# Attention statistics as a software pipeline: staging, scaling and combining of three different groups in one step, with two sets of PSUM banks

**Profile.** The page is one execution under the profiler, slowest core; times in us unless marked ns, Lnnn a source line. Parts: engine busy times, 40 slices in busy tenths (PEclk is TensorE's granted clock), DMA queues, the critical chain, the costliest instruction groups (busy, mean ns, idle before and its releaser), DMA issues. The chain is left out here.

```text
span 16497.1 us, 232669 instructions
## 1 busy us (share of the span) xinstructions
PE 12321.2 (75%) x80920; PEld 6844.9 (41%) x80920; DVE 9268.5 (56%) x14967; ACT 5536.9 (34%) x7926; POOL 8583.0 (52%) x8027
## 2 busy tenths in 40 slices
PE   5554358888882027777887888788879999999998
PEld 2553124444441015555555555555523333333333
DVE  4456877777774333333333333333337777777777
ACT  1112444444441000001111111100037777777776
POOL 0112420000001127777777777777727777777777
PEclk9999986666665568888998999888989999999999
DMA  4212433333334974445555555544430120210201
GB/s 91 48 28 51 93 67 57 58 58 58 57 58 124 206 166 126 123 126 146 141 139 147 141 137 142 141 125 125 121 68 21 22 48 21 49 23 19 52 21 31
DMA packets 1399386, 1433.29 MB, mean 87 GB/s; under 512 B 517616, under 2 KB 1143296, under 8 KB 1386304
## 3 DMA queue, kind: packets, MB, share of 16 engines
q1 hardware_dynamic: 1106560, 768.60, 22.1%
q0 software_dynamic: 221184, 604.27, 13.1%
q10 hardware_dynamic: 70976, 50.83, 1.0%
HBM read 1062.04 MB, written 277.23 MB: 81 GB/s over the span
## 5 line engine op out<-in xcount | busy, mean ns | idle before, releaser
L1486 POOL DMA_INDIRECT dc_g<-corners,dc_idx x4608 | 4385.2, 952 | 1367.1 <-issue 1323.2
L1584 PE MATMUL dc_ps<-ident,dc_s 128*128 128x128 f32 x20480 | 2698.3, 300 | 1028.4 <-DVE dc_s L1683 1028.2
L2156 POOL TENSOR_TENSOR df_sq<-df_sq 128x512 f32<-128x512 f32 x1920 | 2516.1, 1323 | 1208.0 <-ACT df_sq L2104 1163.9
L1584 PEld LDWEIGHTS dc_ps<-ident,dc_s 128*128 128x128 f32 x20480 | 2643.8, 215 | 1133.3 <-issue 776.7
L2251 DVE SCALAR_TENSOR_TENSOR df_pr<-df_pk,vecs,df_h 128x512 f32<-128x512 f32 x2880 | 2093.8, 742 | 609.0 <-PE df_pk L2045 348.4
L2104 ACT ACTIVATE df_sq<-df_pk,vecs 128x512 f32<-128x512 f32 x2880 | 1934.8, 685 | 965.4 <-DVE df_pr L2251 942.4
L1683 DVE TENSOR_TENSOR dc_s<-dc_g,dc_pt 128x2304 f32<-128x2304 f32 x512 | 1296.5, 2552 | 1510.5 <-DMA dc_g<-corners,dc_idx 1073.8
L1536 ACT ACTIVATE dc_st<-dc_ps 128x512 f32<-128x512 f32 x640 | 327.1, 609 | 4048.5 <-PE dc_ps L1584 4048.5
L761 POOL TENSOR_TENSOR at_md<-at_mt,at_own 64x512 bf16<-64x512 f32 x256 | 266.2, 1040 | 2560.7 <-DVE at_mt L975 2560.7
L2042 PE MATMUL df_pk<-df_t,df_wp 64*128 64x512 f32 x3840 | 1355.7, 641 | 203.4 <-ACT df_sq L2104 153.7
L948 DVE SCALAR_TENSOR_TENSOR at_x<-at_pq,hconst,at_x 128x256 f32<-128x256 f32 x2048 | 857.2, 470 | 515.6 <-PE at_pq L798 324.5
(11 more groups left out here) (295 smaller groups left out, 16713.9 us busy)
## 6 DMA issues: line engine op xcount, KB each, us to landing
df_h<-df_h SPq DMA_DIRECT2D x160, 512.0 KB, 7.1
dc_g<-corners,dc_idx POOLq DMA_INDIRECT x4608
corners<-dc_xt SPq DMA_DIRECT2D x90, 512.0 KB
at_a<-y SPq DMA_DIRECT2D x192, 192.0 KB
dc_cvx<-x SPq DMA_DIRECT2D x192, 192.0 KB, 4.9
dc_xp<-x SPq DMA_DIRECT2D x32, 1024.0 KB, 21.8
dc_raw<-x SPq DMA_DIRECT2D x224, 128.0 KB, 5.4
x<-dc_xo SPq DMA_DIRECT2D x224, 128.0 KB
```

Of the source, the lines that this page charges most:

```text
L1486: nc.gpsimd.indirect_dma_start(gt[:, r, k, :, :].rearrange("p a c -> p (a c)"), None, image, bass.IndirectOffsetOnAxis(ap=idx[:, s, r, k:k ...
L1584: t = nc.tensor.matmul(ps[:, j, 128 * r:128 * r + 128], sm[:, r % 2, a, 2 * j:2 * j + 2, :].rearrange("p k c -> p (k c)"), env.ident[:, :] ...
L2156: nc.gpsimd.tensor_tensor(a, a, sq[:, (KK * n + other) % RING, :], ALU.add).then_inc(nadded, 1)
```

**Starting point.**

| what | value |
|---|---|
| median of 3 runs | 16501.71 us (16489.26 to 16508.3) |
| profiled execution, own time | 16499.18 us |
| span in the profile | 16497.1 us |
| TensorE matmul busy | 12321.2 us, 75% |
| VectorE busy | 9268.5 us, 56% |
| ScalarE busy | 5536.9 us, 34% |
| GpSimd busy | 8583.0 us, 52% |
| granted TensorE clock, mean | 0.853 |
| this stage, from and to | 473 to 1508 us |

**Reference program.**

```python
xp = jnp.transpose(x, (0, 3, 1, 2)).reshape(b * W, c, H)
y = jax.nn.relu(jnp.einsum('oc,ncl->nol', w_qkv, xp))
y = _bn(y, gamma1, beta1, (0, 2))
qkv = y.reshape(-1, head_dim, hp, H)
q = qkv[:, :, :qk_dim]
k = qkv[:, :, qk_dim:2 * qk_dim]
v = qkv[:, :, 2 * qk_dim:]
qk = jnp.einsum('nhcp,nhci->nhpi', q, k)
qr = jnp.einsum('nhcp,cpi->nhpi', q, q_pos) * gate_qr
kr = jnp.einsum('nhcp,cpi->nhpi', k, k_pos) * gate_kr
att = _bn(jnp.concatenate([qk, qr, kr], axis=1), gamma_att, beta_att, (0, 2, 3))   # needs mean and variance of qk, qr, kr
```

**Patch.** The functions of each engine are written as steps. In one step VectorE stages group g+1, scales group g and combines group g-1; TensorE projects group g+1 and then makes the Gram matrices of group g. `py` and `pg` get a set of two banks for each s, and `pb`, used ahead of the loop, lies in the second set of `pg`. The two multiplications of the scaling come before its two additions. The first and the last two groups of each image are written out, and the loop covers the 14 pairs between. ScalarE's program differs only in the bank that it reads. The work on each group is the same.

```diff
--- before.py
+++ after.py
@@ -279,11 +279,27 @@
         acc = sb("as_acc", [128, 3, 33])
         tm = sb("as_tm", [128, 4, 33])
         one = sb("as_one", [128, 1])
-        py = m.enter_context(nc.psum_tensor("as_py", [128, 2, 512], F32))
-        pg = m.enter_context(nc.psum_tensor("as_pg", [128, 2, 512], F32))
-        pb = m.enter_context(nc.psum_tensor("as_pb", [128, 2, 512], F32))
+        py = m.enter_context(nc.psum_tensor("as_py", [128, 2, 2, 512], F32))
+        pg = m.enter_context(nc.psum_tensor("as_pg", [128, 2, 2, 512], F32))
+        pb = pg[:, 1, :, :]
         block = m.enter_context(nc.Block())
         ones_cols = lambda t: t.rearrange("p (a b) -> p a b", b=33)[:, :, 32]
+
+        def units(eng, step):
+            for b in range(B):
+                for s in range(2):
+                    step(b, s, s)
+                with eng.Fori(1, PER - 1) as i:
+                    for s in range(2):
+                        step(b, 2 * i + s, s)
+                for s in range(2):
+                    step(b, NG - 2 + s, s)
+
+        def following(b, g):
+            return (b + 1, 0) if isinstance(g, int) and g == NG - 1 else (b, g + 1)
+
+        def preceding(b, g):
+            return (b - 1, NG - 1) if isinstance(g, int) and g == 0 else (b, g - 1)
 
         @block.sync
         def _(sp):
@@ -340,7 +356,7 @@
                             act.wait_ge(grammed, (b * PER + i) * 4)
                             for k in range(2):
                                 act.wait_ge(projected, (b * PER + i) * 4 + 2 * s + k + 1)
-                                src = py[:, k, :].rearrange("p (n f) -> p n f", n=4)
+                                src = py[:, s, k, :].rearrange("p (n f) -> p n f", n=4)
                                 dst = yt[:, s, k, :, :].rearrange("p n (q f) -> p n q f", q=2)[:, :, :, 0:32]
                                 nc.scalar.activation(dst, src[:, :, 0:64].rearrange("p n (q f) -> p n q f", q=2),
                                                      ACT.Relu).then_inc(evacuated, 1)
@@ -372,26 +388,39 @@
                         last = nc.tensor.matmul(pb[32 * j:32 * j + 32, r % 2, 33 * a + 32:33 * a + 33], w, one[:, :],
                                                 start=True, stop=True, tile_position=(0, 32 * j))
                 last.then_inc(tables_made, 1)
-            with pe.Fori(0, B * PER) as v:
-                for s in range(2):
-                    for k in range(2):
-                        pe.wait_ge(staged, v * 4 + 2 * s + k + 1)
-                        if k == 0:
-                            pe.wait_ge(v_ready, v * 2 + s)
-                            pe.wait_ge(evacuated, v * 4 + 2 * s)
-                        for n in range(4):
-                            last = nc.tensor.matmul(py[:, k, 128 * n:128 * n + 128], xw[:, s, k, n, :], env.wqkv[:, :],
-                                                    start=True, stop=True)
-                        last.then_inc(projected, 1)
-                    for k in range(2):
-                        pe.wait_ge(affine, v * 4 + 2 * s + k + 1)
-                        pe.wait_ge(used, v * 2 + s)
-                        for n in range(4):
-                            for q in range(2):
-                                y = yt[:, s, k, n, 33 * q:33 * q + 33]
-                                last = nc.tensor.matmul(pg[32 * n:32 * n + 32, k, 64 * q:64 * q + 33], y[:, 0:32], y,
-                                                        start=True, stop=True, tile_position=(0, 32 * n))
-                        last.then_inc(grammed, 1)
+
+            def project(b, g, s):
+                u = b * NG + g
+                for k in range(2):
+                    pe.wait_ge(staged, 2 * u + k + 1)
+                    if k == 0 and not (isinstance(u, int) and u < 2):
+                        pe.wait_ge(v_ready, u - 1)
+                        pe.wait_ge(evacuated, 2 * u - 2)
+                    for n in range(4):
+                        last = nc.tensor.matmul(py[:, s, k, 128 * n:128 * n + 128], xw[:, s, k, n, :], env.wqkv[:, :],
+                                                start=True, stop=True)
+                    last.then_inc(projected, 1)
+
+            def gram(b, g, s):
+                u = b * NG + g
+                for k in range(2):
+                    pe.wait_ge(affine, 2 * u + k + 1)
+                    if k == 0 and not (isinstance(u, int) and u < 2):
+                        pe.wait_ge(used, u - 1)
+                    for n in range(4):
+                        for q in range(2):
+                            y = yt[:, s, k, n, 33 * q:33 * q + 33]
+                            last = nc.tensor.matmul(pg[32 * n:32 * n + 32, s, k, 64 * q:64 * q + 33], y[:, 0:32], y,
+                                                    start=True, stop=True, tile_position=(0, 32 * n))
+                    last.then_inc(grammed, 1)
+
+            def step(b, g, s):
+                if not (isinstance(g, int) and b * NG + g == B * NG - 1):
+                    project(*following(b, g), 1 - s)
+                gram(b, g, s)
+
+            project(0, 0, 0)
+            units(pe, step)
 
         @block.vector
         def _(dve):
@@ -412,42 +441,60 @@
                                         ALU.mult).then_inc(tables_kept, 1)
             dve.wait_ge(tables_kept, 8)
             dve.wait_ge(ones_set, 4)
-            base, PERU = c.n, 7
-            def unit(b, par, i, s, loaded):
-                    u = (b * PER + i) * 2 + s
-                    g = i * 2 + s
-                    c = Steps(dve, link, base + u * PERU)
-                    dve.wait_ge(img[par], loaded)
-                    dve.wait_ge(projected, (b * PER + i) * 4)
-                    sc = (env.gsc[0:64, bass.ds(b, 1)], env.gsh[0:64, bass.ds(b, 1)], ALU.mult, ALU.add)
-                    nc.vector.tensor_scalar(xw[:, s, 0, :, :], xi[:, par, :, bass.ds(g * 4, 4)].rearrange("c h w -> c w h"),
-                                            *sc).then_inc(staged, 1)
-                    nc.vector.tensor_scalar(xw[:, s, 1, :, :], xi[:, par, bass.ds(g * 4, 4), :], *sc).then_inc(staged, 1)
-                    for k in range(2):
-                        y = yt[:, s, k, :, :]
-                        bc = lambda t: t[:, :].rearrange("p (o f) -> p o f", o=1).broadcast_to([128, 4, 66])
-                        dve.wait_ge(evacuated, u * 2 + k + 1)
-                        c.run(nc.vector.tensor_tensor(y, y, bc(s66), ALU.mult))
-                        nc.vector.tensor_tensor(y, y, bc(t66), ALU.add).then_inc(affine, 1)
-                    dve.wait_ge(grammed, u * 2 + 1)
-                    c.run(nc.vector.tensor_tensor(tm[:, 0, :], pg[:, 0, 64:97], env.same_head[:, :], ALU.mult))
-                    c.run(nc.vector.tensor_tensor(tm[:, 1, :], pg[:, 0, 0:33], tm[:, 0, :], ALU.mult))
-                    c.add(nc.vector.tensor_tensor(acc[:, 0, :], acc[:, 0, :], tm[:, 1, :], ALU.add))
-                    dve.wait_ge(grammed, u * 2 + 2)
-                    for q in range(2):
-                        c.add(nc.vector.tensor_tensor(tm[:, 2 + q, :], pg[:, 1, 64 * q:64 * q + 33],
-                                                      bq[:, q, bass.ds(g, 1), :].rearrange("p a f -> p (a f)"), ALU.mult))
-                    c.wait()
-                    nc.vector.tensor_tensor(acc[:, 1:3, :], acc[:, 1:3, :], tm[:, 2:4, :], ALU.add).then_inc(used, 1)
-                    dve.wait_ge(used, u + 1)
-                    assert c.n == PERU, c.n
-
-            with dve.Fori(0, 2) as bb:
-                for par in range(2):
-                    with dve.Fori(0, PER) as i:
-                        for s in range(2):
-                            unit(bb * 2 + par, par, i, s, (bb + 1) * 16)
-            c = Steps(dve, link, base + 2 * B * PER * PERU)
+            base, AFFINE, COMBINE = c.n, 2, 5
+
+            def stage(b, g, s):
+                u = b * NG + g
+                if isinstance(g, int) and g == 0:
+                    dve.wait_ge(img[b % 2], 16 * (b // 2) + 16)
+                if not (isinstance(u, int) and u < 2):
+                    dve.wait_ge(projected, 2 * u - 2)
+                sc = (env.gsc[0:64, b:b + 1], env.gsh[0:64, b:b + 1], ALU.mult, ALU.add)
+                nc.vector.tensor_scalar(xw[:, s, 0, :, :], xi[:, b % 2, :, bass.ds(g * 4, 4)].rearrange("c h w -> c w h"),
+                                        *sc).then_inc(staged, 1)
+                nc.vector.tensor_scalar(xw[:, s, 1, :, :], xi[:, b % 2, bass.ds(g * 4, 4), :], *sc).then_inc(staged, 1)
+
+            def scale(b, g, s):
+                u = b * NG + g
+                c = Steps(dve, link, base + u * AFFINE + (max(u - 1, 0) if isinstance(u, int) else u - 1) * COMBINE)
+                bc = lambda t: t[:, :].rearrange("p (o f) -> p o f", o=1).broadcast_to([128, 4, 66])
+                for k in range(2):
+                    dve.wait_ge(evacuated, u * 2 + k + 1)
```

(35 more changed lines are left out.)

**After the run.** Faster: a run takes 2.4% less time than it did.

| | before | after |
|---|---|---|
| median | 16505.0 us (8 runs, 16489.12 to 16524.55) | 16105.95 us (8 runs, 16084.17 to 16125.09) |
| ratio | | 0.9757, 95% interval 0.9746 to 0.9768 |
| profiled span | 16497.1 us | 16053.7 us |
| this stage: first staging to last moment | 1033.3 us (473.6 to 1506.9) | 646.8 us (471.9 to 1118.7) |
| attention stage: first to last `at_pq` matmul | 2783.1 us | 2727.3 us |

The kernel became faster by 399 us. The stage alone gave back 387 us.

A forecast was written before the change was run, and what follows sets the result against it. It took the sequence of 8.09 us a group, not any engine, to bound the stage. 64 pairs of 10.9 us make 698 against 1035 us; less 10 us, 327 us saved: 16,175 us, range 16,110 to 16,290 us.

The forecast's parts named there:

- 10.9 us for a pair of groups: In the stage's loop: 10.3 us of VectorE work, waits and branch plus 0.6 us for ScalarE; 64 pairs make 698 us.
- waits within its chains: VectorE's idle time inside its instruction chains in the stage, taken at about 0.17 us a group.
- the branch: VectorE's idle time at the loop's branch, about 1.0 us a pair, read from 69 us before the staging on 128 groups.
- TensorE's side: TensorE's time for a pair in the stage: 9.4 us and a branch of its own, about as much as VectorE.
- the change removes no work: In the stage, each group keeps 4.70 us of TensorE and 4.49 us of VectorE; only their overlap changes.
- The coupling by ScalarE: ScalarE waits for all Gram matrices of the pair before, coupling TensorE and VectorE once per pair: 0.6 us, an estimate.
- The side effects: New straight code at each image and v stores queued behind image loads: 10 us given back, an estimate.
- The way to slower: Denser work halves TensorE's clock in the stage: at least 9.4 us a group, 1203 us, kernel about 16,680 us; slower 0.03.

**Why the forecast had the way right and fell 72 us short.**

**The main cause.** The stage was a chain of staging, projection, evacuation, scaling, Gram matrices and combining for one group, with no engine busy more than 58% of it. The change put the staging of the next group ahead of the scaling and the combining behind it, so that TensorE's projection and VectorE's work overlap. The stage went from 1033.3 to 646.8 us, which is 387 of the 399 us. In the old order the second set of PSUM banks alone gave 9 us; the new order with one set of banks gave 369 us; staging ahead with the combining in the same step gave 133 us. So the order is the cause. Combining one group later on top of the earlier staging gave the other 254 us (900.4 to 646.8 us); combining later without staging earlier was not tried. The second set of banks is worth 15 to 17 us of the stage. The change also puts the two multiplications ahead of the two additions and reorders the combining; that was not tried alone, but VectorE's idle time within these two chains only went from 22 to 18 us.

**The step that missed: 10.9 us for a pair of groups.** A pair was summed as 8.98 us of VectorE work, 0.34 us of waits in its chains and 1.0 us at the loop's branch, together 10.3 us, and 0.6 us for ScalarE's wait. It took 9.85 us. By the trace after, and by that of a kernel in which ScalarE waits only for the group whose buffer it overwrites, so that VectorE alone sets the pace:

| us a pair | forecast | changed kernel | ScalarE's wait relaxed |
|---|---|---|---|
| VectorE busy | 8.98 | 8.64 | 9.12 |
| waits within its chains | 0.34 | 0.3 | 0.3 |
| idle at the branch | 1.0 | 0.46 | under 0.1 |
| idle for ScalarE | 0.6 | 0.36 | 0 |
| the pair | 10.9 | 9.85 | 9.41 |

The chain waits are four groups of instructions with 4.4 us of idle time each, over 64 pairs; gaps of about 0.1 us a pair are left over. The pair was forecast 1.07 us too long, 68 us over 64 pairs. The term that was off most is the branch: 67 us of idle time before the staging in the kernel before were taken for a fixed cost of the branch. Before, VectorE drained its own last addition and then turned, 0.94 us at the turn and 0.17 us in the middle of the pair; without that drain 0.46 us were left at the turn, and with ScalarE's wait relaxed as well next to nothing (1.2 us of idle time in 270 us). Taking out the drain alone was not tried. Even the 0.46 us cost nothing in the changed kernel, since no projection waits for the staging behind them. Why VectorE stands idle there was not tested. An idle gap measured next to a wait is the gap of that order of instructions and not a constant. TensorE's side was taken at 9.4 us a pair and a branch; it was busy 8.8 us, since the Gram matrices of a group run in one piece, 90 us where they took 121, so "the change removes no work" was not quite so in busy time either.

**The coupling by ScalarE was named rightly and priced too high.** It does set the pace: from one set of Gram matrices to the same set a pair later, the chain is Gram matrices 0.70 us, ScalarE's start 0.17, evacuation 0.41, scaling 2.41, combining 1.48, staging 0.98 and projection 3.70, together 9.85 us. With ScalarE waiting for the group that it overwrites and not for the pair, a pair took 9.41 us and the stage 625.0 us, 22 us less. So the coupling costs 0.34 to 0.44 us a pair, not 0.6.

**The side effects were taken at 10 us and were 17, which hid a little of the miss.** The stage took 646.8 us where 64 pairs of 9.85 us are 630. The forecast had 698 + 10 = 708 us, 61 us more. Of the 72 us by which the kernel gained more than forecast, 60 are the stage's (387 for 327) and 12 lie outside it (below). ScalarE waited 18.8 us in two places for v's stores, before which image loads had been queued, against 2.8 us before:

```profile
...
ACT as_v L365 <- DMA v_t<-as_v: 18.8, 2, 9.8
...
```

The groups that are written out, the other half of that estimate, cost less than those in the loop and not more. At the start of the first image it is 4.33 us from one set of Gram matrices (482.55) to the next (486.88), where half a pair of the loop is 4.92 us:

```profile
...
482.55 0.70 PE L413 MATMUL as_pg<-as_y 128*32 128x33 f32 x32
...
486.88 0.70 PE L413 MATMUL as_pg<-as_y 128*32 128x33 f32 x32
...
```

**The way to slower was built on a wrong reading of the clock.** It said that a clock brought down from 1.00 to a half would cost 9.4 us a group and end at 16,680 us. The trace after did record 0.50 in this stage, and nothing became longer. The same kernel before, traced twice, recorded 1.00 once and 0.50 once, with a stage of 1033.3 us both times. The durations of TensorE's own instructions tell its rate. The projections of the stage, first in the kernel before (recorded clock 1.00 all through) and then in the changed one (count: shortest/median/longest ns, first and last start):

```profile
...
L383 PE MATMUL as_py<-wqkv,as_w x2048: 417/418/551, 474.7 to 1503.4; 64*128 64x128 f32 x187
...
```

```profile
...
L400 PE MATMUL as_py<-wqkv,as_w x2048: 272/418/580, 472.8 to 1113.7; 64*128 64x128 f32 x187
...
```

In the changed kernel those of about 272 ns are the first ones, up to 474.7 us, where the recorded clock falls from 1.00 to 0.50:

```profile
...
472.90:474.60 1.70, 1.70 (x16) 1.70 (x17) 1.70 (x4) 0.60 (x2) 0.00 (x0) 1.00 0.00 0
475.00:477.00 2.00, 2.00 (x11) 2.00 (x10) 1.65 (x4) 0.68 (x3) 1.22 (x2) 0.50 0.00 0
...
```

So 272 ns is a projection record at the full clock and 418 ns one at half, and in the kernel before not one of the 2048 was at the full clock, though the record says 1.00 for all. The stage behind this one shows the same with one shape, before the change (recorded 1.00), after it (0.50), and last the same shape in the last stage of the kernel before, where the recorded clock is 0.96:

```profile
...
L603 PE MATMUL sp_ps<-sp_w,wqkv x256: 1054/1058/1220, 1538.0 to 2197.9; 64*128 64x512 f32 x128
...
```

```profile
...
L650 PE MATMUL sp_ps<-sp_w,wqkv x256: 1053/1058/1221, 1150.7 to 1810.5; 64*128 64x512 f32 x128
...
```

```profile
...
L2042 PE MATMUL df_pk<-df_t,df_wp x3840: 588/590/1221, 12239.0 to 16456.6; 64*128 64x512 f32 x192
...
```

They take 1058 ns under both records and 590 ns in the last stage. So both stages ran at the lower of the two levels (1.2 GHz) before the change already, and so did the 8 projections of a group: 3.75 us under a recorded 1.00 and 3.77 us under 0.50. The 4.70 us of TensorE a group that the forecast counted already had the half clock in them, and there was nothing left to lose. The Trainium skill, TensorE: Matmul & The Clock Gate, section Seeing it yourself, warns that the clock's events in a trace have been seen to be unreliable and are not to be trusted fully; this case agrees, with 1.00 and 0.50 for the same 1033.3 us.

**What lies outside the stage.** The first two traces differ by a further 56 us in the attention stage. It is not the change: over eight traces that stage took 2660 to 2783 us, and with both kernels run side by side it took 2718.9 us before and 2730.0 us after. It goes with TensorE's rate there, by the same count of matmuls: busy 2317.7 us at a mean granted clock of 0.64 in the trace of 2783 us, 2226.1 us at 0.66 in the changed kernel's of 2727 us, and 2121.0 us at 0.72 in the one of 2660 us. What sets that clock from trace to trace was not tested. In the medians 12 us more than the stage's 387 were gained, and 30 us more than its 385 in the comparison side by side (16466.72 to 16051.44 us). That remainder is less than the attention stage alone differs by from trace to trace; where it comes from was not settled. The measured median lies only 4 us below the forecast's range; what missed is the pair of groups above, by 68 us over the stage.

**What to carry to other kernels.**

Where two engines each are busy little more than half the time and wait for each other in turn, look at what stands between one's result and the other's next input: here the combining of the last group stood ahead of the staging of the next, and staging earlier gave 133 us, and moving the combining one group later a further 254 us. Double the buffers last: once the order was right, the second set of PSUM banks gave 15 to 17 us, and without the order 9 us. When a wait is removed, look at what the freed engine then runs beside: relaxing ScalarE's wait took away 0.9 us of VectorE's idle time a pair and gave back 0.44, as the staging then ran beside GpSimd's work and became longer. Before pricing a fall of TensorE's clock, compare matmuls of one shape between stages; the record alone can be wrong by a factor of two.

**What the runs showed of the hardware.**

- The granted clock of a trace can read 1.00 where TensorE runs at half. In three of the eight traces it reads 1.00 from the start of the program up to its first fall at 2.0 to 2.3 ms; in the other five it falls within 3 us of 474 us, and the durations in this stage and the next are those of the half clock in all eight from there on. One shape's records tell the levels apart: 272 and 418 ns (64x128, 128 columns, f32), 590 and 1058 ns (512 columns).
- VectorE's instructions were often longer when GpSimd was scaling v beside them. The addition on `yt` took 0.43 or 0.83 us in the kernel before: 432 to 434 ns in the 128 times that GpSimd did not run beside it, and 803 to 831 ns in the 128 times that it did. With ScalarE's wait relaxed GpSimd met the staging instead, and that took 1255 ns on average where it took 848 ns in the changed kernel, while the scaling fell to 430 and 435 ns. The combining's instructions that read `pg` in PSUM were not longer: 185 and 193 ns before, where GpSimd never ran beside them, and 184 and 193 ns after, where it did in about half of the groups. The Trainium skill, SBUF — State Buffer, section Who interferes with whom, states that a `tensor_tensor` with both inputs in SBUF contends with GpSimd's reads and that `tensor_scalar` can in some modes. The first agrees with 0.43 and 0.83 us; the staging is a `tensor_scalar` and was stretched too, but whether it runs in such a mode, or was held up behind a stretched instruction, no run here shows. The stretch moved and did not go away: VectorE's busy time a pair rose from 8.64 to 9.12 us.
